# Relaid recurrence buffers, outer products with the step innermost, and later read sums in the first block

## What was changed

`pred` goes from (chunk, step, j, i) to (chunk, j, step, i), so the deltas come out as (j, step). `kb_end` goes from (step, i) to (chunk, i, step). The outer product then runs over (j, i, step) in place of (step, j, i): its write into `outer`, whose rows hold 4 products and the decayed state, has the step innermost. ScalarE's copies into `pred` and `delta` are reordered to match. In block 0, 12 of the 16 read sums stand at chunks 18 to 29 in place of 10 to 13, 18 to 21 and 26 to 29; the later blocks keep theirs at 22 to 31.

```diff
-        pred = during.take(2 * PART * CK * HD * (HD + 1)).rearrange("p (c t j i) -> p c t j i", t=CK, j=HD, i=HD + 1)
+        pred = during.take(2 * PART * CK * HD * (HD + 1)).rearrange("p (c j t i) -> p c j t i", t=CK, j=HD, i=HD + 1)
...
-        kb_end = att.take(P * HD).rearrange("p (t i) -> p t i", i=HD)
+        kb_end = att.take(P * HD).rearrange("p (c i r) -> p c i r", i=HD, r=CK)
...
-                act.activation(pred[:, at:at + PART, :, :, HD].rearrange("p c t j -> p (c t) j"),
-                               z[:, PARTS[part_k] * CK:PARTS[part_k + 1] * CK, HD:], ACT.Copy).then_inc(addends_ready, 1)
+                values = z[:, PARTS[part_k] * CK:PARTS[part_k + 1] * CK, HD:].rearrange("p (c t) j -> p c j t", t=CK)
+                act.activation(pred[:, at:at + PART, :, :, HD], values, ACT.Copy).then_inc(addends_ready, 1)
...
-                act.activation(delta.rearrange("p (c r) j -> p c (r j)", r=CK)[:, cs], delta_ps[:, part_k % 2],
+                act.activation(delta.rearrange("p (c r) j -> p c r j", r=CK)[:, cs],
+                               delta_ps[:, part_k % 2].rearrange("p c (j r) -> p c r j", r=CK),
                                ACT.Copy).then_inc(states_kept, 1)
...
                 for r in range(CK - 1):
-                    dve.tensor_tensor(ke_c[:, :, r], kb_c[:, :, r], over(now[CK - 2 - r][:, :, CK - 1], 2, HD), ALU.mult)
-                link(dve.tensor_copy(ke_c[:, :, CK - 1], kb_c[:, :, CK - 1]))
+                    dve.tensor_tensor(kb_end[:, :, :, r], kb_c[:, :, r], over(now[CK - 2 - r][:, :, CK - 1], 2, HD),
+                                      ALU.mult)
+                link(dve.tensor_copy(kb_end[:, :, :, CK - 1], kb_c[:, :, CK - 1]))
...
-            FIRST_SUM_AT = (10, 11, 12, 13, 18, 19, 20, 21, 26, 27, 28, 29)
+            FIRST_SUM_AT = tuple(range(18, NC - 2))
...
                     k = mark(dve.tensor_tensor(
-                        pred[:, at, :, :, 0:HD], over(z_c[:, c, :, 0:HD], 2, HD),
-                        over(st.rearrange("p (j i) -> p j i", i=HD), 1, CK), ALU.mult))
+                        pred[:, at, :, :, 0:HD], over(z_c[:, c, :, 0:HD], 1, HD),
+                        over(st.rearrange("p (j i) -> p j i", i=HD), 2, CK), ALU.mult))
...
-                    k = mark(dve.tensor_reduce(de.rearrange("p (t j) -> p t j", j=HD), pred[:, at], AX.X, ALU.add))
+                    k = mark(dve.tensor_reduce(de.rearrange("p (j t) -> p j t", t=CK), pred[:, at], AX.X, ALU.add))
...
                     link(dve.tensor_tensor(
-                        outer[:, :, 0:CK].rearrange("p (j i) s -> p s j i", i=HD),
-                        over(ke_c[:, c], 2, HD), over(de.rearrange("p (t j) -> p t j", j=HD), 3, HD), ALU.mult))
+                        outer[:, :, 0:CK].rearrange("p (j i) r -> p j i r", i=HD),
+                        over(kb_end[:, c], 1, HD), over(de.rearrange("p (j r) -> p j r", r=CK), 2, HD), ALU.mult))
```

More of the change, by code:

```diff
@@ L1381, in keys_to_end @@
             def keys_to_end(n):
-                kb_c, ke_c = by_step(kb), by_step(kb_end)
+                kb_c = by_step(kb)
                 now = [by_step(decay[:, d, 1:]) for d in range(3)]
                 for r in range(CK - 1):
-                    dve.tensor_tensor(ke_c[:, :, r], kb_c[:, :, r], over(now[CK - 2 - r][:, :, CK - 1], 2, HD), ALU.mult)
-                link(dve.tensor_copy(ke_c[:, :, CK - 1], kb_c[:, :, CK - 1]))
+                    dve.tensor_tensor(kb_end[:, :, :, r], kb_c[:, :, r], over(now[CK - 2 - r][:, :, CK - 1], 2, HD),
+                                      ALU.mult)
+                link(dve.tensor_copy(kb_end[:, :, :, CK - 1], kb_c[:, :, CK - 1]))
             def dots(a, outs, d0):
@@ L1474, in recurrence @@
             def recurrence(n, more=True):
-                z_c, ke_c = by_step(z), by_step(kb_end)
+                z_c = by_step(z)
                 mark, reached = chain.mark, chain.reached
-                link(dve.tensor_copy(pred[:, 0:PART, :, :, HD].rearrange("p c t j -> p (c t) j"),
-                                     z[:, 0:PART * CK, HD:]))
+                link(dve.tensor_copy(pred[:, 0:PART, :, :, HD], z_c[:, 0:PART, :, HD:].rearrange("p c t j -> p c j t")))
                 for c in range(NC):
```

## What the kernel has to compute

```python
def step(carry, x):
    vec, St = carry
    u, r, c, ca, sa, qt, kt, vt, at, bt = x
    ...
    pred = jnp.einsum('bhij,bhi->bhj', St, kt)
    delta = vt - pred
    S_new = at[..., None, None] * St + bt[..., None, None] * (kt[..., :, None] * delta[..., None, :])
    read = jnp.einsum('bhij,bhi->bhj', S_new, qt)
    return ((vec_new, S_new), (vec_new, read))
```

## The kernel as it stood

| | before |
|---|---|
| median of 3 runs | 1187.26 us |
| the profiled execution | 1186.59 us, span 1184.4 us |
| VectorE busy | 852.3 us (72%) |
| TensorE busy | 814.4 us (69%) |
| GpSimd busy | 696.9 us (59%) |
| ScalarE busy | 483.3 us (41%) |
| chain that ended last | PE 44%, DVE 30%, POOL 12%, issue 6%, ACT 5%, DMA 2% |

### One profiled run, no edit

How to read it: one execution, slowest core, us unless ns; L and a number is a source line. 1 busy time by engine, 2 the same in 40 slices (tenths; PEclk the granted TensorE clock), 3 DMA queues, 4 the chain that set the end, 5 groups by cost and what they waited for, 6 DMA issues and landing times.

```text
span 1184.4 us, 19191 instructions
## 1 busy us (share of the span) xinstructions
PE 814.4 (69%) x5196; PEld 674.5 (57%) x5197; DVE 852.3 (72%) x1784; ACT 483.3 (41%) x874; POOL 696.9 (59%) x939
## 2 busy tenths in 40 slices
PE   6279999995778941289635983501156579999990
PEld 6169999995435421244424443301146579999990
DVE  5766555554829859899998999898945855565653
ACT  3654444441466342524633544401124634444440
POOL 2027777672029864498959896898700067777750
PEclk9989999998887955669666976655665789999996
DMA  8101111112100000000000000000014011111116
GB/s 355 71 16 49 48 47 47 47 47 97 63 36 19 1 0 0 1 18 1 1 1 1 0 1 1 1 0 0 0 74 175 36 42 48 47 47 49 47 34 219
DMA packets 16213, 52.80 MB, mean 45 GB/s; under 512 B 5464, under 2 KB 5856, under 8 KB 15392
## 3 DMA queue, kind: packets, MB, share of 16 engines
q1 hardware_dynamic: 7072, 33.57, 7.4%
q0 software_dynamic: 9088, 18.63, 5.2%
HBM read 35.53 MB, written 16.65 MB: 44 GB/s over the span
## 4 chain that ended last, share of the span: by engine, by line
PE 44%; DVE 30%; POOL 12%; issue 6%; ACT 5%; DMA 2%; DVEq 0%; SPq 0%; POOLq 0%; ACTq 0%; PEldq 0%
PE gate_up_ps L538 22%; PE xt_eo_ps L548 11%; DVE arena L1497 5%; DVE gate_up_ps L1503 4%; DVE arena L1457 3%; DVE arena L1484 3%; POOL arena L1678 3%; DVE xt_eo_ps L1494 3%; PE turn L478 2%; DVE arena L1487 2%; PE turn L598 2%; PE turn L496 2%; PE xt_eo_ps L525 1%; DMA arena<-y_dram 1%; ACT arena L781 1%
## 5 line engine op out<-in xcount | busy, mean ns | idle before, releaser
L538 PE MATMUL gate_up_ps<-arena 128*128 128x128 f32 x2272 | 279.4, 277 | 0.0
L538 PEld LDWEIGHTS gate_up_ps<-arena 128*128 128x128 f32 x2272 | 267.6, 194 | 0.0
L1628 POOL DMA_INDIRECT arena<-xn_dram,token_of x142 | 140.9, 992 | 188.1 <-DVE token_of L1230 143.8
L1637 POOL DMA_INDIRECT y_dram<-arena,dest_of x142 | 143.8, 1013 | 85.1 <-issue 54.9
L804 ACT ACTIVATE arena<-gate_up_ps 128x512 f32<-128x512 f32 x142 | 84.9, 598 | 167.6 <-PE gate_up_ps L538 167.6
L548 PE MATMUL xt_eo_ps<-arena 128*128 x1136 | 150.3, 275 | 1.3 <-DVE arena L1265 1.3
L548 PEld LDWEIGHTS xt_eo_ps<-arena 128*128 128x128 f32 x1136 | 138.2, 192 | 1.7 <-issue 1.7
L1256 DVE TENSOR_TENSOR arena<-arena,gate_up_ps 128x512 f32<-128x512 f32 x142 | 97.6, 687 | 52.3 <-ACT arena L804 30.1
L1745 POOL TENSOR_TENSOR arena<-states,arena 128x512 f32<-128x512 f32 x64 | 81.2, 1268 | 66.9 <-ACT arena L1060 38.0
L1272 DVE COPY arena<-arena 128x512 f32 x142 | 61.1, 430 | 78.9 <-issue 77.9
L810 ACT ACTIVATE arena<-arena 128x512 f32 x142 | 89.6, 631 | 57.6 <-PE gate_up_ps L538 56.2
(11 more groups left out here) (253 smaller groups left out, 1643.1 us busy)
## 6 DMA issues: line engine op xcount, KB each, us to landing
arena<-y_dram SPq DMA_DIRECT2D x16, 512.0 KB, 5.1
xn_dram<-arena SPq DMA_DIRECT2D x10, 512.0 KB, 2.6
arena<-gate_wt SPq DMA_DIRECT2D x2, 2048.0 KB, 10.1
arena<-up_wt SPq DMA_DIRECT2D x2, 2048.0 KB, 14.5
arena<-down_wt SPq DMA_DIRECT2D x2, 2048.0 KB, 18.8
arena<-xn_dram,token_of POOLq DMA_INDIRECT x142, 2.6
y_dram<-arena,dest_of POOLq DMA_INDIRECT x142, 2.3
X<-hidden SPq DMA_DIRECT2D x4, 512.0 KB, 6.0
```

Of the source, the lines that this page charges most:

```text
L538: last = pe.matmul(ps[:, k % 2, c * P:(c + 1) * P], weights[:, k % 2, c * P:(c + 1) * P], xsT[:, k % 2, :], start=True, stop=True)
L1628: pool.indirect_dma_start(out=rows[:, k, :], out_offset=None, in_=xn_dram, in_offset=bass.IndirectOffsetOnAxis(ap=token_of[:, j:j + 1], ax ...
L1637: pool.indirect_dma_start(out=y_dram, out_offset=bass.IndirectOffsetOnAxis(ap=dest_of[:, j:j + 1], axis=0), in_=eo[:, j % STORES, :], in_o ...
```

## Timing with the edit

| | before | after |
|---|---|---|
| median | 1187.35 us (4 runs, 1186.95 to 1189.01) | 1159.86 us (4 runs, 1158.92 to 1162.07) |
| span of the profiled execution | 1184.4 us | 1158.2 us |
| VectorE busy | 852.3 us | 837.6 us |
| GpSimd busy | 696.9 us | 696.9 us |

A forecast was written before the change was run, and what follows sets the result against it. The prediction took VectorE's serial chain to bound the kernel where the change acts. Its terms, 25.6 + 13.3 - 4.5 - 2 = 32 us, gave 1155 us, with 8 chances in 10 for 1147 to 1173.

The forecast's parts named there:

- The outer product: VectorE's product in each of 128 chunks: 617 to about 417 ns by writing runs of four, 25.6 us less in all.
- The wait in block 0: Block 0's read sum at chunk 10 waits 13.26 us for GpSimd; moved to chunk 18 it waits no more, 13.3 us less.
- The end keys: Key products, now writing with a step of 16 bytes: 2 to 3 us lost if each costs 0.2 us more.
- What comes back in blocks 1 to 3: At the first read sums of blocks 1 to 3, VectorE waits 1.5 us each for GpSimd: 4.5 us lost in all.
- block 1's slack of about 3 us: In block 1, GpSimd's first terms ready at about 577, their sum starting at 580.62: about 3 us of slack.
- The rival end: Runs of four or reordered reads cost 0.85 us an outer product: 30 us more against 13 saved, 1204 us; slower 0.04.

## Looking back

### Why the prediction was right about the direction and too high in its gain

**The main cause.** Two changes made the kernel 27.5 us faster, from 1187.35 to 1159.86 us. VectorE's outer product of key and delta, one in each of 128 chunks of 4 tokens, fell from 617 to 421 ns: 25.1 us less of VectorE's work. With the relaid buffers alone 12.6 us of that reached the time (1175.3 against 1187.9 us), with the end keys, which became slower, counted in. And the read sums of the first block of 32 chunks, in which VectorE adds up terms that GpSimd makes, were put later and removed a 13.3 us wait for GpSimd; alone they gave 12.7 us (1175.1 us).

**The outer product: right.** The prediction put its cost down to a write with a step of 20 bytes from element to element and expected about 417 ns. With the order and the reads as before and only the target laid out so that the writes lie side by side, it took 421 ns, so the write is the cause. The prediction did not say that the relaid inputs are needed too: with the order turned and the inputs left in place, read with a step of 32 bytes, the outer product took 595 ns and the kernel 1190.5 us. The Trainium skill's "SBUF — State Buffer" (Specifications) says that SBUF has lines of 16 bytes, wants at least two accesses in a line for full bandwidth, and has each crossing to a new line pay a penalty. The runs agree for a write and for a read: 421 ns for writes side by side and 617 with a step of 20 bytes, 495 ns for a reduction that reads with a step of 4 bytes and 716 with one of 256. Runs of four at a step of five elements, which put three or four elements into each 16 bytes, took 421 ns as well.

**The wait in block 0: right.** It was to go whole, since eight more chunks of the scan cover GpSimd's delay. In the kernel after, the first sum stands at chunk 18 and starts without a wait, and block 0 became 16.9 us shorter.

**The end keys: a little more than forecast.** Their write now has a step of 16 bytes; 2 to 3 us were forecast and 2 counted. Three products a block went from 415 to 624 ns and a copy from 415 to 634, over four blocks 12 x 0.21 + 4 x 0.22 = 3.4 us.

**What comes back in blocks 1 to 3: the step that was mis-sized.** GpSimd makes the read terms of a block only after the block's rotation, at its own time. So the prediction had VectorE, now faster, wait 1.5 us at the first read sum of each of these blocks, at chunk 22: 4.5 us in all. Of the 4.5 us that 23 shorter outer products shed ahead of it, the sum came only 2.4, 2.0 and 0.5 us earlier in its block: about 8.7 us were lost.

- The waits at the sums grew by 0.4, 0 and 3.3 us. That their 3.7 us are near the forecast 4.5 is luck, since they are neither spread as forecast nor all of the loss.
- In block 3 the loss is mostly the wait. The prediction took block 1's slack of about 3 us (2.5 by the trace: terms complete at 578.14 us, sum at 580.62) for every block, and block 3 had none: its sum waited 1.6 us in the kernel before and 4.9 after.
- In blocks 1 and 2 the loss hardly shows as a wait. Four VectorE instructions that reduce the next block's rotation angles stand just ahead of the sum, and beside GpSimd's work they slowed from 5.0 to 7.0 us. The forecast left this out. With the 2.3 us that they slowed in block 0, and the copies that open the blocks (1.7 to 3.2 us in all), VectorE spent 7.8 us more that no term held.

Of 6.3 us less work a block, blocks 1 to 3 kept 3.6, 3.2 and 3.0, the last with 1.2 us less waiting for TensorE among it.

The slowing and the waits are not simply added. With the angle instructions moved to chunk 28, into a pause of GpSimd, they took about 2.5 us a block again, yet the sums of blocks 1 and 2 then waited 6.3 and 5.2 us and came only 1.0 and 1.9 us earlier, and the kernel took 1163.8 us. GpSimd's first terms are the bound there, and the slowed angles had mostly been filling the time; in block 0, where the sum does not wait, the 2.3 us were won. With the sums of blocks 1 to 3 also put three chunks later it took 1154.0 us.

**The total.** 1155 us was forecast with a range of 1147 to 1173, and 1159.86 was measured: 27.5 us came where 32 were expected. The terms as measured, 25.1 and 13.3 won, 8.7 and 3.4 lost, come to 26.3 us, and the span of the profiled execution fell by 26.2. The smaller differences outside these terms, such as the 2.3 us of block 0's angles and the 1.2 us at TensorE, nearly cancel. The rival end, 1204 us through runs of four that cost more than the old write, did not happen: runs of four at a step of five elements take 421 ns, as little as 256 writes that lie side by side.

### What to carry to other kernels

On a serial chain, compare an instruction with others of the same size and memories; where it is half again as long, look at the step of its write and its reads, and try the layout on every buffer that it touches, since turning the order alone moves the cost to the reads. When a chain on one engine gets faster, find every later point where it takes something from another engine, read the slack at each of them, and count only what the other engine's schedule leaves; a consumer that waits there can be moved behind more of the chain's own work. Instructions placed just ahead of such a point may grow in the profile at little cost: here 7.0 us of them, moved away, brought the sum behind them 1.0 and 1.9 us forward. Where nothing is waited for behind them, their growth counts in full.

### What the runs showed of the hardware

Some VectorE instructions that work in SBUF alone stand while GpSimd works. Three of the four angle instructions have two inputs there, and took 0.69 us each in a pause of GpSimd and up to 3.03 us in the kernel after; the fourth, with one input, took 0.43 and up to 1.37. The copy that opens a block took 0.41 us where it started between two of GpSimd's instructions and 1.03 where GpSimd was at work when it started; the read sums, reductions over one input in SBUF, kept 0.75 us beside GpSimd. The copies after:

```profile
508.92 0.41 DVE L1481 COPY arena<-arena 128x256 f32<-128x256 f32 x1 [0.28 <-DVE X L1552]
...
629.64 1.03 DVE L1481 COPY arena<-arena 128x256 f32<-128x256 f32 x1 [0.28 <-DVE X L1552]
```

It is not always one of GpSimd's instructions that is waited out: the 3.03 us in block 0 went across at least three in a row, until GpSimd paused. The chunk's own products, which read one input from PSUM, kept their 417 and 421 ns beside the same rotation. The Trainium skill's "SBUF — State Buffer" (Who interferes with whom) has the two engines share a pair of ports as an exclusive lock, held for a whole instruction. The trace agrees that the loser stands, and shows it lose to several in a row.

The last block ends with a short run of matmuls that VectorE waits for, and TensorE's granted clock there differed between profiled executions. The same group of eight in the kernel after and then with the relaid buffers alone:

```profile
850.10 1.16 PE L700 MATMUL turn<-mem_w,arena 128*128 128x128 f32 x8
```

```profile
864.24 2.08 PE L700 MATMUL turn<-mem_w,arena 128*128 128x128 f32 x8
```

The granted clock was 1.00 from 846.55 to 851.26 us in the first, the higher of its two levels (2.4 GHz), and 0.50 from 858.33 to 866.30 us in the second, the lower (1.2 GHz). TensorE had stood for about 27 us until 839.57 and 851.35 us and then worked on 34 matmuls of the same sizes in both, so what raised the clock earlier in one is not shown. VectorE's wait for these matmuls was 8.3 us before, 7.1 after and 11.2 with the relaid buffers alone: up to 4 us between profiles, in a stretch that no edit touched.
